# Weight sums stored by GpSimd during the key/value loop, operands streamed back, low parts and 1/deviation on VectorE

## The diff under test

- GpSimd makes all sums of the weights in 80 units of 4 x 256 columns: each is loaded into a ring of three buffers, summed by four operations, and stored to DRAM (`up_sums`, `down_sums`). These units start when the key/value weights are split, during the key/value loop; the first `high_down` waits for all of them to be stored.
- In the first half each operand, block or sum, is loaded one at a time into a ring (four buffers for up, three for down); ScalarE makes the high part with the scale in it, and VectorE every low part. The separate scaling of the down blocks goes, and GpSimd makes no low parts.
- 1/deviation: eight or so small dependent operations on VectorE (an integer start value, three Newton steps) in place of two on GpSimd.
- The output bias `b_o` and `b_2` are added by VectorE in the first addition of a group, from one row tile; `bias_s` on GpSimd goes. The results of the first half move into the first two quads of the second half.
- The copies of `x` to `out` are issued by GpSimd, in 8 pieces, and the softmax weights are computed after the second quad. The first products wait for the sums of `x` that they read instead of all.
- In `down`, `s3` and `s2` stand after the first pair of additions instead of before them.

```diff
-            def reciprocal_deviation(u, n):
-                pool.wait_ge(var_ready, n)
-                nc.gpsimd.tensor_tensor(var[u][:, :], mv[u][:, 1:2], eps_c[:, :], ALU.add).then_inc(var_eps, 1)
-                pool.wait_ge(var_eps, n)
-                nc.gpsimd.tensor_tensor(rstd[u][:, :], var[u][:, :], power_c[:, :], ALU.pow).then_inc(rstd_ready, 1)
...
+            def load_unit(u):
+                kind, n, c = UNITS[u]
+                src = w_up[n] if kind == "up" else w_down[n].rearrange("p (b c) n -> p b (c n)", b=4)
+                pool.dma_start(sum_ring[u % 3], src[:, :, c * (BLOCK // 2):(c + 1) * (BLOCK // 2)]).then_inc(sum_loaded[u % 3], 16)
+
+            def store_unit(u):
+                kind, n, c = UNITS[u]
+                to = up_sums[n] if kind == "up" else down_sums[n]
+                pool.wait_ge(sum_made, 4 * u + 4)
+                pool.dma_start(to[:, :, c * (BLOCK // 2):(c + 1) * (BLOCK // 2)], sum_ring[u % 3]).then_inc(sum_stored[u % 3], 16)
+
+            def up_unit(u):
+                w11, w12, w22, w21 = (sum_ring[u % 3][:, b, :] for b in range(4))
+                pool.wait_ge(sum_loaded[u % 3], 16 * (u // 3 + 1))
+
+                nc.gpsimd.tensor_tensor(w21, w11, w21, ALU.subtract).then_inc(sum_made, 1)
+                pool.wait_ge(sum_made, 4 * u + 1)
+                nc.gpsimd.tensor_tensor(w22, w22, w21, ALU.subtract).then_inc(sum_made, 1)
+                pool.wait_ge(sum_made, 4 * u + 2)
+                nc.gpsimd.tensor_tensor(w11, w22, w11, ALU.add).then_inc(sum_made, 1)
+                nc.gpsimd.tensor_tensor(w12, w12, w22, ALU.subtract).then_inc(sum_made, 1)
...
+            load_unit(0)
+            load_unit(1)
+            for u in range(len(UNITS)):
+                if UNITS[u][0] == "up":
+                    up_unit(u)
+                else:
+                    down_unit(u)
+                store_unit(u)
+                if u + 2 < len(UNITS):
+                    if u >= 1:
+                        pool.wait_ge(sum_stored[(u - 1) % 3], 16 * ((u - 1) // 3 + 1))
+                    load_unit(u + 2)
...
             def high_down(n, j):
...
+                d = 7 * n + j
+                act.wait_ge(down_loaded[d % DS], 16 * (d // DS + 1))
                 if n:
                     act.wait_ge(down_done, 28 * (n - 1) + 4 * j + 4)
                     act.wait_ge(down_saved[j], 16 * n)
-                else:
+                elif j == 0:
                     act.wait_ge(sums_stored, 1)
-                nc.scalar.activation(down_ring[:, j, :, HI, :], w_pair(name), ACT.Copy).then_inc(down_hi, 1)
+                    stored(act, len(UNITS))
+                nc.scalar.activation(down_ring[:, j, :, HI, :], down_stage[d % DS].rearrange("p (c n) -> p c n", c=2),
+                                     ACT.Copy, scale=WM).then_inc(down_hi, 1)
...
+            def low_down(n, j):
+                d = 7 * n + j
+                dve.wait_ge(down_hi, d + 1)
+                nc.vector.scalar_tensor_tensor(down_ring[:, j, :, LO, :], down_stage[d % DS].rearrange("p (c n) -> p c n", c=2),
+                                               WM, down_ring[:, j, :, HI, :], ALU.mult, ALU.subtract).then_inc(down_w[j], 16)
...
-                if half and k == 2 * GROUPS:
-                    for i in range(PAIRS, HALF_TILES):
-                        result(0, i)
+                if half and k in (2 * GROUPS, 2 * GROUPS + 1):
+                    for i in range(PAIRS):
+                        result(0, i + PAIRS * (k % 2))
...
                     add_down(n, j, 1)
+                    if j == 0 and not last:
+                        s3(k)
+                        s2(k)
```

More of the change, by code:

```diff
@@ L168, in x_sum, with stored @@
             return x_op((("T1", "T3"), ("T4", "T2"))[s][b])
[L172 to L191, removed]
+        UP_AT = {"11": 0, "12": 1, "22": 2, "S1": 0, "S4": 1, "S2": 2, "S3": 3}
+        DOWN_AT = {"11": 0, "22": 2, "21": 3, "T2": 0, "T3": 1, "T1": 2, "T4": 3}
+        UNITS = [("up", k, c) for k in range(3) for c in range(2)]
+        for n in range(GROUPS):
+            UNITS += [("down", n, c) for c in range(4)]
+            UNITS += [("up", k, c) for k in (2 * n + 3, 2 * n + 4) if k < 2 * GROUPS for c in range(2)]
+        def stored(eng, units):
+            for u in range(3):
+                last = [i for i in range(units) if i % 3 == u][-1:]
+                for i in last:
+                    eng.wait_ge(sum_stored[u], 16 * (i // 3 + 1))
         G_STAGE = {"11": 0, "12": 1, "S4": 1, "22": 2, "21": 3, "S3": 3, "S2": 4, "S1": 5}
@@ L262, in build @@
         mv = [sb(f"mv{u}", [P, 2], F32) for u in range(2)]
-        var = [sb(f"var{u}", [P, 1], F32) for u in range(2)]
+        root = [sb(f"root{u}", [P, 4], F32) for u in range(2)]
         rstd = [sb(f"rstd{u}", [P, 1], F32) for u in range(2)]
@@ L383, in slots, with downs_under, downs_in @@
             return slice(at, at + BLOCK)
+        def downs_under(n):
+            if n % GROUPS == GROUPS - 2:
+                return {3: (0,), 4: (1,), 5: (2,), 6: (3,)}
+            return {3: (0,), 5: (1,)}
+        def downs_in(k):
+            if k % 2 and k < 2 * GROUPS:
+                return (k - 1) // 2, {1: (0, 1, 2, 3), 2 * GROUPS - 1: (4, 5, 6)}.get(k, (2, 3))
+            return k // 2 - 1, (4, 5, 6) if 0 < k < 2 * GROUPS else ()
         VALUES = ("11", "22", "12", "21")
@@ L468, in _ @@
[L468 to L492, removed]
+            def load_up_op(a):
+                k, j = a // 7, a % 7
+                name = UP_A[j]
+                if a >= US:
+                    sp.wait_ge(up_w[(a - US) % 7], 16 * ((a - US) // 7 + 1))
+                if name[0] == "S":
+                    stored(sp, UNITS.index(("up", k, 1)) + 1)
+                src = (up_sums if name[0] == "S" else w_up)[k, :, UP_AT[name], :]
+                sp.dma_start(up_stage[a % US], src).then_inc(up_loaded[a % US], 16)
@@ new lines, in load_down_op @@
+            def load_down_op(d):
+                n, j = d // 7, d % 7
+                name = B_OF[DOWN[j]]
+                if d >= DS:
+                    sp.wait_ge(down_w[(d - DS) % 7], 16 * ((d - DS) // 7 + 1))
+                if name[0] == "T":
+                    stored(sp, UNITS.index(("down", n, 3)) + 1)
+                src = (down_sums[n] if name[0] == "T" else w_down[n].rearrange("p (b c) n -> p b (c n)", b=4))
+                sp.dma_start(down_stage[d % DS], src[:, DOWN_AT[name], :]).then_inc(down_loaded[d % DS], 16)
@@ L493, in save_up @@
+            def save_up(k, products):
                 for j in products:
@@ L574, in _ @@
-            sp.dma_start(bo_row, b_o.to_broadcast((P, D))).then_inc(bo_loaded, 16)
+            sp.wait_ge(sums_done, 1)
+            for a in range(US):
+                load_up_op(a)
+            last = 2 * pairs
+            at = sp.value_load(start_i[0:1, ds(last, 1)], min_val=0, max_val=SLOTS)
+            sp.wait_ge(win_ready, last + 2)
+            sp.wait_ge(win_stored, 16 * last + 32)
+            apart(sp)
+            sp.dma_start(win_dram[:, :, ds(at, P)], window[0]).then_inc(win_stored, 16)
@@ new lines, in _ @@
+            sp.wait_ge(win_stored, 16 * last + 48)
+            apart(sp)
+            kept = sp.value_load(start_i[0:1, TILES + 1:TILES + 2], min_val=0, max_val=SLOTS)
+            tails = sp.value_load(loops_i[0:1, 1:2], min_val=1, max_val=SLOT_TILES + 1)
+            with sp.Fori(0, tails) as n:
+                at = nc.s_assert_within(kept + n * P, 0, SLOTS)
+                sp.wait_ge(tail_stored, 16 * n + 16)
+                apart(sp)
+                sp.dma_start(win_dram[:, :, ds(at, P)], window[0]).then_inc(tail_stored, 16)
@@ new lines, in _, with save_x_sum @@
+            sp.wait_ge(tail_stored, 16 * tails + 16)
+            sp.nop().then_inc(sums_stored, 1)
+            save_up(0, range(7))
+            def save_x_sum(i, name):
+                sp.wait_ge(xsum_lo, 16)
+                sp.dma_start(xop_dram[X_NAMES.index(name)], t_stage[:, i]).then_inc(xsum_saved, 16)
+            save_up(1, range(4))
+            save_x_sum(0, "T1")
+            for d in range(DS):
+                load_down_op(d)
+            save_up(1, range(4, 7))
+            save_x_sum(1, "T3")
@@ new lines, in _ @@
+            save_up(2, (0, 1, 2))
+            save_down(0, (0, 1))
+            save_x_sum(2, "T4")
+            save_up(2, (3, 4, 5))
+            save_down(0, (2, 3))
+            save_up(2, (6,))
+            save_x_sum(3, "T2")
+            load_row(b_o)
+            save_down(0, (4, 5, 6))
+            for n in range(GROUPS - 1):
+                for j in range(7):
+                    save_up(2 * n + 3, (j,))
+                    save_down(n + 1, downs_under(n).get(j, ()))
+                if n == 0:
+                    sp.wait_ge(down_added, 10)
+                    load_row(b_2)
+                if n == ATT_GROUPS - 1:
+                    save_s(n)
+                if n < GROUPS - 2:
```

(153 more changed lines are left out.)

289 lines of the change are left out of this document (67 added, 222 removed).

## The computation

```python
xn = layernorm(x)                                   # x: 4 x 1024 x 1024, float32
q, k, v = xn@Wq.T + bq, xn@Wk.T + bk, xn@Wv.T + bv
kv = cumsum((elu(k)+1) * v, axis=1)                 # along each sequence
s = ((elu(q)+1) * kv * HEAD_DIM**-0.5) @ Wo.T + bo
# feed-forward: 8 experts' capacity of 256 each, top 2, all with the same weights
probs = softmax(xn @ router_w.T); top_p, top_i = top_k(probs, 2)
keep = position of the token in its expert < 256
h = gelu(xn @ w1.T + b1) @ w2.T + b2                # w1: 4096 x 1024, w2: 1024 x 4096
f = sum over the two choices of keep * h * top_p
out = x + s * silu(f)
```

## Baseline

| | before |
|---|---|
| time, median of 3 | 2236.69 us |
| profiled execution, its own time | 2233.41 us |
| its span | 2231.7 us |
| TensorE busy | 2012.0 us (90%) |
| VectorE busy | 1329.5 us (60%) |
| ScalarE busy | 729.2 us (33%) |
| GpSimd busy | 513.2 us (23%) |
| mean granted clock of TensorE | 0.963 |
| TensorE busy in 1600 to 2150 us | 546.89 of 550 us |
| TensorE busy in 700 to 1000 us | 270.76 of 300 us |
| TensorE busy in 1400 to 1500 us | 61.14 of 100 us |
| longest wait of TensorE in 2150 to 2232 us, for VectorE L1438 | 10.0 us |

### Profiler output for the unedited kernel

One profiled execution on the slowest core, in us unless ns is written; L12 is line 12 of the kernel. 1 busy time (PEld: TensorE's weight loads), 2 busy tenths in 40 slices (PEclk: granted clock), 3 DMA queues, 4 the chain that ended last, 5 costly groups with the idle time before them and its releaser, 6 DMA issues.

```text
span 2231.7 us, 26073 instructions
## 1 busy us (share of the span) xinstructions
PE 2012.0 (90%) x9380; PEld 910.3 (41%) x9380; DVE 1329.5 (60%) x1833; ACT 729.2 (33%) x1128; POOL 513.2 (23%) x336
## 2 busy tenths in 40 slices
PE   7699999997879999899899888669999999999974
PEld 2245554553334334334334333224444444444431
DVE  3666665664777657766766766365544454454553
ACT  1332222222644344344344343242222222221211
POOL 1000000000333644653654655410000000000032
PEclk9899999998989999999999999889999999999987
DMA  8511111114534466436535549843353333333324
GB/s 299 201 57 38 38 56 38 56 38 128 201 130 173 165 198 216 176 116 210 184 128 179 194 146 311 256 126 115 103 179 108 100 103 98 102 106 102 98 101 76
DMA packets 136833, 303.94 MB, mean 136 GB/s; under 512 B 12640, under 2 KB 73120, under 8 KB 131104
## 3 DMA queue, kind: packets, MB, share of 16 engines
q1 hardware_dynamic: 121152, 280.58, 37.4%
q0 software_dynamic: 3424, 8.45, 2.2%
q10 hardware_dynamic: 12160, 13.63, 2.0%
HBM read 194.58 MB, written 124.83 MB: 143 GB/s over the span
## 4 chain that ended last, share of the span: by engine, by line
PE 68%; DVE 11%; issue 6%; ACT 5%; DMA 4%; POOL 3%; ACTq 1%; DVEq 0%; SPq 0%; POOLq 0%
PE pair L1741 26%; PE pair L1703 21%; PE pair L1626 16%; DVE arena L1412 2%; DMA arena<-x_t 2%; PE pair L1558 2%; PE pair L1599 1%; DVE arena L1438 1%; POOL arena L694 1%; DVE arena L1349 1%; DVE arena L1394 1%; DVE arena L1379 1%; ACT arena L879 1%; DMA arena<-w_up 1%; ACT arena L866 1%
## 5 line engine op out<-in xcount | busy, mean ns | idle before, releaser
L1741 PE MATMUL pair<-arena 128*128 128x512 f16 x3360 | 751.0, 385 | 81.8 <-DVE arena L1438 54.6
L1703 PE MATMUL pair<-xnT,arena 128*128 128x512 f16 x2400 | 536.2, 383 | 60.7 <-ACT arena L937 41.7
L1741 PEld LDWEIGHTS pair<-arena 128*128 128x128 f16 x3360 | 330.4, 99 | 499.5 <-issue 90.2
L1438 DVE SCALAR_TENSOR_TENSOR arena<-pair,arena 128x1024 f32<-128x1024 f32 x248 | 301.3, 1220 | 191.2 <-PE pair L1741 191.1
L1626 PE MATMUL pair<-arena 128*128 128x512 f16 x1728 | 383.6, 380 | 3.4 <-DVE xnT L409 3.4
L1703 PEld LDWEIGHTS pair<-xnT,arena 128*128 128x128 f16 x2400 | 235.2, 99 | 355.5 <-ACT arena L937 44.6
L955 ACT ACTIVATE arena<-arena 128x512 f16<-128x512 f32 x280 | 170.5, 624 | 428.5 <-PE pair L1741 351.8
L1626 PEld LDWEIGHTS pair<-arena 128*128 128x128 f16 x1728 | 169.5, 98 | 197.2 <-issue 6.2
L1412 DVE SCALAR_TENSOR_TENSOR arena<-arena 128x512 f16<-128x512 f32 x280 | 215.7, 778 | 27.5 <-ACT arena L955 25.1
L1703 PE MATMUL pair<-xnT 128*128 128x512 f16 x960 | 213.7, 379 | 0.0
L694 POOL TENSOR_TENSOR arena<-arena 128x1024 f16<-128x1024 f32 x70 | 156.9, 2253 | 191.4 <-ACT arena L879 191.4
(11 more groups left out here) (184 smaller groups left out, 1630.6 us busy)
## 6 DMA issues: line engine op xcount, KB each, us to landing
down_dram<-arena SPq DMA_DIRECT2D x70, 512.0 KB, 2.9
arena<-down_dram SPq DMA_DIRECT2D x70, 512.0 KB, 3.3
up_dram<-arena SPq DMA_DIRECT2D x100, 256.0 KB, 3.2
arena<-up_dram SPq DMA_DIRECT2D x100, 256.0 KB, 2.6
arena<-w_up SPq DMA_DIRECT2D x18, 1024.0 KB, 6.3
arena<-x_t SPq DMA_DIRECT2D x8, 2048.0 KB, 8.4
arena<-w_down SPq DMA_DIRECT2D x10, 1536.0 KB, 7.3
arena<-x SPq DMA_DIRECT2D x20, 512.0 KB, 4.5
```

The source lines that it names most:

```text
L1438: ins = nc.vector.scalar_tensor_tensor(to, src, scale, to, ALU.mult, ALU.add)
L1703: ins = mm(out_to, w[:, a, c * P:(c + 1) * P], x_in_op[:, b, c, :], start=(first and i == 0), stop=(i == 11), skip_group_check=True)
L1741: ins = mm(bank[2 + h][:, (t % 2) * BLOCK:(t % 2 + 1) * BLOCK], g_ops[:, A_NAMES.index(name), c, a, t * P:(t + 1) * P], down_ring[:, j, c, ...
```

## A guess before measuring

TensorE was taken to bound the kernel, with gains possible only where it waits outside the key/value loop. Gains of 45, 30 and 25 us, about 100 us, against a 10 us stall gave 2145 us, range 2095 to 2225 us.

## Timing with the edit

Change in run time: -3.4%.

The changed kernel takes 2162.07 us (median of 4 runs, 2159.74 to 2165.84); the kernel before, beside it, 2237.41 us (2236.39 to 2240.0). The ratio is 0.9663, with a 95% interval of 0.9645 to 0.9681: 75 us or 3.4% faster.

What follows compares the result with a forecast made beforehand.

Steps and rivals of the forecast that it cites:

- Collision in the groups: Feed-forward groups: without GpSimd's sums and low parts slowing VectorE, some 45 us of TensorE's waits go.
- 50 us of low parts: Feed-forward groups: VectorE takes on about 50 us of down low parts, less than the slowdown it loses.
- Half boundary: Between the halves: TensorE's 34.3 us wait and VectorE's 28.4 us wait for GpSimd's output-bias additions go, about 30 us.
- GpSimd in time: Before the first down operand, near 610 us: GpSimd's 80 units end between 560 and 650 us; 10 us stall charged.
- the bound of 1.7 us: GpSimd's units: upper limit per plain DMA issue, taken from the indirect ones, two issues in each unit.
- Reciprocal deviations on VectorE: Key/value loop: reciprocal roots add about 2 us to a 22 us VectorE tile, at an idle point; nothing charged.
- The rest, predicted -25 us: Later start of first products, the same collision in the last group, TensorE's clock after fewer gaps: 25 us gain together.
- The strongest way to the other side: GpSimd's units: slower DMA issues or additions make a unit 9 us, stall over 200 us, 2345 us; slower: chance 0.14.

## Looking back

### Why the prediction held, and which steps missed

The prediction was 2145 us, range 2095 to 2225 us; 2162.07 us lies inside, 17 us above the likeliest time. The main cause of the measured gain is that GpSimd no longer works beside VectorE in the groups of the first half. With it there, the four sums that VectorE makes from SBUF for each pair of products took 1183 to 1583 ns in the mean, and now take 682 to 692 ns; the period of a group fell from 79.7 to 72.5 us, and the stretch from the end of the first `down` to the first half's last one gave 55.0 of the 68.0 us between the spans. With 28 GpSimd additions put back beside each of eight groups, which nothing waits for, the changed kernel became 49 us slower, 45.5 us of it in this stretch, and the group 79.3 us. So the concurrency itself costs the time, not a wait for a result.

That the total came out 17 us from the likeliest time is in part luck: 10 us more than forecast in the groups stand against 19 us less at the half boundary, and costs of 6.6 and 9.1 us came in stretches for which 10 us had been charged on other grounds.

- **Collision in the groups, predicted -45 us: the mechanism right, measured -55.0 us.** TensorE's waits of 43.6 us for VectorE's additions from PSUM are gone from this stretch; so is most of a wait of 5.6 us before its last `down` (0.8 us now), which was not forecast and which no run explains. A new wait of 10.5 us stands against them, and TensorE's own busy time fell by 13.5 us. The argument was that VectorE gets 50 us of low parts and loses more than that in slowdown. The 50 us were too low: the 70 operations took 1223 ns each, 85.6 us in all. The slowdown lost was greater still, since VectorE's busy time in this stretch fell from 462.7 to 440.2 us with the low parts in it. The Trainium skill, "SBUF — State Buffer", section "Who interferes with whom", says that a VectorE instruction with two SBUF inputs contends with a GpSimd instruction that reads SBUF, while one with at most one SBUF input does not outside the 2-port modes. This case agrees for the addition from PSUM, 1219 ns with the additions put back and 1221 ns without, and for three of the four sums, up to 1141 ns against 692 ns; the fourth stayed at 690 ns.
- **The order of two of the sums, now behind the first additions of a `down`: not priced, small.** With them put back in front, the changed kernel took 8 us more by the ratios (3.5 us by the spans), and a group 73.6 instead of 72.5 us.
- **Half boundary, predicted -30 us: the step that failed most; measured -11.4 us.** The prediction read the 28.4 us that VectorE waited for GpSimd's bias additions as their cost. But these additions themselves stood waiting for reloaded rows (14.5 us before the first of the late ones). With the additions alone removed from the kernel before, TensorE's wait went from 34.3 to 19.9 us, so they were 14.4 us. The rest, VectorE standing in order behind the reload, is gone with the results moved, though no run moved them alone; in return came two waits of 8.5 and 8.1 us. Around them VectorE waits 14.2 us for reads of the key/value sums, and DMA moves 250 instead of 213 GB/s in that stretch; that this is what makes the reads late is argued, not shown. TensorE's idle time there fell by 16.3 us and its busy time rose by 4.9 us.
- **GpSimd in time, predicted end 560 to 650 us with a stall of 10 us: the end was right, the cost was in another place.** The 80 units of weight sums had to be stored before the first `down`. The last store is issued at 581.15 us, and nothing stalls for it. A plain DMA costs GpSimd 0.77 us to issue, less than half of the bound of 1.7 us, while an addition beside VectorE takes up to 0.96 instead of 0.79 us. With the units' additions left out the changed kernel took 21 us less: they slow the key/value loop by 4.7 us, and with them the units still run while ScalarE issues the saves of the operands made from x, which takes 15.20 instead of 8.14 us. The products then start another 10.3 us earlier. The kernel before took 12.69 us for these issues without any unit, so that the units' transfers lengthen them is likely and not shown alone.
- **Reciprocal deviations on VectorE, predicted free: nearly.** Without GpSimd's additions the loop still ends 1.9 us later than before the change (528.5 against 526.6 us); that is what they and the units' transfers cost together. With the additions the loop is 6.6 us longer.
- **The rest, predicted -25 us for the start of the first products, the collision in the last group and TensorE's clock: mis-sized, measured -17.2 us.** The stretch between the loop and the first `w_up` products became 2.9 us shorter, and the one from the second half's first `down` to the end 14.3 us. In that last one the 10.0 us wait for a VectorE addition fell to 1.6 us; in the kernel before without the bias additions alone it was 1.1 us. But from the first product to the end of the first `down` the change loses 9.1 us. VectorE waits 22.5 us there for reads of the key/value sums, against 0.7 us before; the median to landing of these reads, over the whole kernel, is 5.1 instead of 2.9 us. That this makes up the loss is argued, not shown. And the streamed operands brought the wait of 10.5 us, with the load in question issued right behind four stores of the attention result, inside the stretch that gained 55.0 us.

The strongest way to the other side that was named, units of 9 us, did not come: a unit took (581 - 120) / 80, about 5.8 us.

### What to carry to other kernels

Before giving GpSimd elementwise work "for free", compare one VectorE operation with two SBUF inputs in a stretch with GpSimd busy and one with it idle; the difference, times the operations in front of a PSUM read, is a first estimate of what the help costs. If the work can't go, put it where VectorE has slack and TensorE does not wait for it, and look at what its transfers then meet. And a wait "for engine X" isn't X's work: look at what X itself waited for before booking it as a gain.

### What the runs showed of the hardware

What an operation loses varies widely. In the key/value loop, beside the units' additions, a 128x1 operation of two inputs on VectorE took 405 ns, and 219 ns with these additions left out; three 128x512 ones took 744, 812 and 1187 ns, and 682 to 692 ns without. In the last group of the kernel before, four 128x512 operations beside GpSimd's 128x1024 additions took 2826 ns each, where 683 ns is their time in the second half. The Trainium skill, "SBUF — State Buffer", section "Who interferes with whom", calls the shared port pair an exclusive lock; the 2826 ns beside additions of 2652 ns fit that. Operations with one input tile and one number per partition were slowed in the loop too: a 128x128 selection in float16 took 425 ns with the additions and 279 ns without them, while conversions from PSUM stayed at 678 and 681 ns.

A wait of some 8 us costs TensorE more than the wait. Its granted clock after the two waits at the half boundary, in windows of the changed kernel (us, then busy us of TensorE, its weight loads, VectorE, ScalarE, GpSimd, then granted clock, DMA share, GB/s):

```profile
1400.00:1411.00 11.00, 9.65 (x36) 3.89 (x36) 6.84 (x12) 3.43 (x6) 0.00 (x0) 0.81 0.88 280
1433.00:1445.00 12.00, 11.01 (x40) 4.42 (x41) 8.15 (x13) 5.08 (x9) 0.00 (x0) 0.78 0.48 142
```

The mean of 0.81 and 0.78 is time at 1.2 GHz mixed with time at 2.4 GHz; 36 matmuls took 9.65 us after the first wait and 10.29 us after the second, and 7.94 us at the full clock.
